# Attention scores from float32 q and k in four row tiles, in place of stacked bf16 parts

### What does this kernel compute?

```python
h = layernorm(x) * (1 + ca) + sa
Q, K, V = split(h @ qkv.T, 3)                 # each (4096, 256), 16 heads of 16
q, k = apply_rope(q), apply_rope(k)           # x * cos + rot(x) * sin
scores = einsum('bhsd,bhtd->bhst', q, k) / sqrt(16) * tril
scores = where(scores == 0.0, -inf, scores)
out = einsum('bhst,bhtd->bhsd', softmax(scores), v)
x = x + ga * (out @ wo.T)
...
```

### What does the change do?

q and k are no longer split. The rope is done as one product with cos and one of a second projection, whose weight rows are rotated by half a head, with sin; GpSimd adds the two. q and k of a group's heads lie in SBUF in float32, head h at partitions 32h to 32h+15 (q) and the 16 behind it (k); DMAs inside SBUF move k to q's partitions. The scores are float32 matmuls over 16 rows, the four heads in four row tiles. V is kept with a one behind each head, so that GpSimd copies nothing. The loops over steps, groups and projection blocks are written out. The layer norm of the projection now normalises on ScalarE. Excerpts:

```diff
-    m.values = sb("values", [P, NT, D])
+    m.values_flat = sb("values", [P, NT * NH * (DH + 1) + 16])[:, :]
...
+def move_k(m, eng, g, columns, sem):
+    for h in range(HG):
+        eng.dma_start(m.k_stack[32 * h:32 * h + DH, g, columns], m.qk[32 * h + DH:32 * h + 2 * DH, g, columns]).then_inc(sem, 16)
...
-                    dve.tensor_tensor(rolled[:, w, 0], low, cos, ALU.mult)
-                    dve.tensor_tensor(rolled[:, w, 1], high, sin, ALU.mult)
-                    dve.tensor_tensor(rolled[:, w, 2], high, cos, ALU.mult)
-                    dve.tensor_tensor(rolled[:, w, 3], low, sin, ALU.mult).then_inc(rolls, 1)
+                    dve.tensor_tensor(products[:, n % 3, 0], ps_p[:, n % 2, 0], tables[:, b % 2, 0], ALU.mult)
+                    dve.tensor_tensor(products[:, n % 3, 1], ps_p[:, n % 2, 1], tables[:, b % 2, 1], ALU.mult).then_inc(rolled, 1)
...
-                    pool.tensor_tensor(rest[:, tile], rot[:, tile], parts[:, tile, 0], ALU.subtract).then_inc(rests, 1)
...
-                    pool.tensor_tensor(parts[:, tile, 2], rest[:, tile], parts[:, tile, 1], ALU.subtract).then_inc(p3s, 1)
...
+                    pool.tensor_tensor(m.qk[:, g, columns(b)], products[:, n % 3, 0], products[:, n % 3, 1], ALU.add).then_inc(rotated, 1)
...
-            def project(w):
+            def project(g):
...
-                        at = w * D + half * P
+                        at = half * 2 * D + g * P
                         for k in range(KC):
-                            last = pe.matmul(ps_p[:, 2 * w + half], w_qkv[:, k, at:at + P], hT[:, s, k], start=k == 0, stop=k == KC - 1)
+                            last = pe.matmul(ps_p[:, n % 2, half], w_qkv[:, k, at:at + P], hT[:, b % 2, k], start=k == 0, stop=k == KC - 1)
...
-                    head = step.g * HG + 2 * pair + h
-                    last = pe.matmul(ps_s[:, (2 * step.slot + pair) % 3, h, step.w0:],
-                                     m.k_stack[:, bass.ds(head, 1), bass.ds(step.kt * P, P)].rearrange("p a n -> p (a n)"),
-                                     q_stack[:, step.j % 2, 2 * pair + h, step.w0:], start=True, stop=True)
+                    at = 32 * (2 * pair + h)
+                    last = pe.matmul(ps_s[:, u % 3, h, step.w0:], m.k_stack[at:at + DH, step.g, step.kt * P:step.kt * P + P],
+                                     m.qk[at:at + DH, step.g, step.j * BT + step.w0:step.j * BT + BT], start=True, stop=True,
+                                     tile_position=(at, 0))
...
-                    last = pe.matmul(ps_o[32 * h:32 * h + 32, step.j % 2, step.w0:], v_pad[:, step.slot, h],
+                    at = (step.kt * NH + step.g * HG + h) * (DH + 1)
+                    last = pe.matmul(ps_o[32 * h:32 * h + 32, step.j % 2, step.w0:], m.values_flat[:, at:at + 32],
                                      probs[:, step.slot, h, step.w0:], start=step.first, stop=step.last,
                                      tile_position=(0, 32 * h))
...
-                score(Step(0, 0, 0, 0), 0)
-                walk(pe, emit)
-                weigh_last_of_group_before(NG)
-                turn_over(NB - 1, NG * NB)
+                before = None
+                ahead = all_steps()
+                score(next(ahead), 0)
+                for step in all_steps():
+                    score(step, 1)
+                    for following in itertools.islice(ahead, 1):
+                        score(following, 0)
+                    if before is not None:
+                        weigh(before)
+                    if step.diag == 2 and step.block > 0:
+                        turn_over(step.block - 1)
+                    before = step
+                weigh(before)
+                turn_over(BLOCKS - 1)
...
-                pool.tensor_copy(v_pad[:, step.slot, :, 0:DH], src.rearrange("p a (h d) -> p (a h) d", h=HG)).then_inc(v_in, 1)
```

More of the change, by code:

```diff
@@ L4 @@
+import itertools
 from contextlib import ExitStack
@@ L36 @@
 BIG = 3e38
[L40 to L114, removed]
 class Store:
@@ L157, in allocate @@
     place_weights(m)
-    m.kload_first = ctx.enter_context(nc.semaphore("kload_first"))
-    m.kload_last = ctx.enter_context(nc.semaphore("kload_last"))
-    m.stored = [ctx.enter_context(nc.semaphore(f"stored{w}")) for w in range(4)]
+    m.k_moved = ctx.enter_context(nc.semaphore("k_moved"))
+    m.k_moved_last = ctx.enter_context(nc.semaphore("k_moved_last"))
     return m
@@ L343, in clear_slots, with staged @@
     m.zeroed_expected = 16 * fill.shape[0]
[L346 to L362, removed]
+def staged(stages, blocks=NB):
+    for t in range(blocks + max(skew for skew, _ in stages)):
+        for skew, stage in stages:
+            if 0 <= t - skew < blocks:
+                stage(t - skew)
@@ new lines, with __init__, statistics, deviation @@
+class Norm:
+    def __init__(self, m, sem, name, a):
+        self.m = m
+        self.stats = a.take(2, TT, 6)
+        self.mv = a.take(2, TT, 2)
+        self.var = a.take(2, TT)
+        self.scale = a.take(2, TT)
+        self.offset = a.take(2, TT)
+        self.st, self.averaged, self.prepared, self.scaled, self.normed = (
+            sem(f"{name}_{s}") for s in ("st", "averaged", "prepared", "scaled", "normed"))
+    def statistics(self, dve, b, tiles):
+        for t in range(TT):
+            last = dve.bn_stats(self.stats[:, b % 2, t], tiles[:, t])
+        last.then_inc(self.st, 1)
+        dve.wait_ge(self.st, b + 1)
+        for t in range(TT):
+            last = dve.bn_aggr(self.mv[:, b % 2, t], self.stats[:, b % 2, t])
+        last.then_inc(self.averaged, 1)
+    def deviation(self, pool, b):
+        s = b % 2
+        pool.wait_ge(self.averaged, b + 1)
+        pool.tensor_scalar(self.var[:, s], self.mv[:, s, :, 1], EPS, None, ALU.add).then_inc(self.prepared, 1)
+        pool.tensor_scalar(self.offset[:, s], self.mv[:, s, :, 0], -1.0, None, ALU.mult).then_inc(self.prepared, 1)
+        pool.wait_ge(self.prepared, 2 * b + 2)
+        pool.tensor_tensor(self.scale[:, s], self.var[:, s], self.m.mhalf[:], ALU.pow).then_inc(self.scaled, 1)
+        pool.wait_ge(self.scaled, 2 * b + 1)
+        pool.tensor_tensor(self.offset[:, s], self.offset[:, s], self.scale[:, s], ALU.mult).then_inc(self.scaled, 1)
+    def normalise(self, act, b, out, tiles):
+        s = b % 2
+        act.wait_ge(self.scaled, 2 * b + 2)
+        for t in range(TT):
+            last = act.activation(out[:, t], tiles[:, t], ACT.Identity, bias=self.offset[:, s, t:t + 1], scale=self.scale[:, s, t:t + 1])
+        last.then_inc(self.normed, 1)
@@ L382, in phase_project @@
         a = Carver(m.arena, m.project_at)
-        tables = a.take(2, 2, BT)
         x = a.take(2, TT, D)
-        xn = a.take(2, TT, D)
+        xn = a.take(TT, D)
         hT = a.take(2, KC, BT)
         w_qkv = m.w_qkv
[L388 to L392, removed]
+        a = Carver(m.arena2)
+        tables = a.take(2, 2, BT)
+        products = a.take(3, 2, BT)
+        sq = a.take(NG, BT, dt=BF16)
         sign = a.take(2, 2, D)
         size = a.take(2, 2, D)
[L395 to L400, removed]
         norms = a.take(NT)
@@ L423, in phase_project, with columns @@
         block = ctx.enter_context(nc.Block())
+        def columns(b):
+            return slice(b * BT, b * BT + BT)
         @block.sync
         def _(sp):
[L427 to L451, removed]
@@ L455, in _, with first_keys @@
+            def first_keys(b):
+                sp.wait_ge(rotated, NG * (b + 1))
+                for g in range(2):
+                    move_k(m, sp, g, columns(b), m.k_moved_last if b == NB - 1 else m.k_moved)
+            staged([(0, load_x), (1, load_tables), (3, first_keys)])
         @block.vector
         def _(dve):
[L457 to L478, removed]
-                last.then_inc(xns, 1)
@@ L481, in finish_modulation, with statistics @@
-            def finish_modulation(b, s, h):
-                if not (isinstance(b, int) and b == 0):
+            def statistics(b):
+                dve.wait_ge(x_in[b % 2], 16 * (b // 2 + 1))
+                ln.statistics(dve, b, x[:, b % 2])
+                if b == 0:
+                    dve.wait_ge(w_in, 16)
+                    dve.tensor_copy(bones, bones_f).then_inc(consts, 1)
+            def finish_modulation(b):
+                if b != 0:
                     return
@@ L517, in rotate @@
-            def rotate(w):
-                def stage(b, s, h):
-                    dve.wait_ge(rolls, 2 * b + w + 5)
-                    for half, op in enumerate((ALU.subtract, ALU.add)):
-                        tile = 2 * w + half
-                        dve.wait_ge(rests, 4 * b + tile + 1)
-                        dve.wait_ge(sqs, 4 * b + tile + 1)
-                        dve.tensor_tensor(rot[:, tile], rolled[:, w, 2 * half], rolled[:, w, 2 * half + 1], op).then_inc(rots, 1)
-                return stage
@@ L612, in _, with square, keep_v, stage @@
```

(224 more changed lines are left out.)

339 lines of the change are left out of this document (118 added, 221 removed).

### What does the profiler show before the change?

One profiled execution on the slowest core, in us unless ns is written; L12 is line 12 of the kernel. 1 busy time (PEld: TensorE's weight loads), 2 busy tenths in 40 slices (PEclk: granted clock), 3 DMA queues, 4 the chain that ended last, 5 costly groups with the idle time before them and its releaser, 6 DMA issues. The chain is left out here.

```text
span 2367.5 us, 39021 instructions
## 1 busy us (share of the span) xinstructions
PE 1999.8 (84%) x10196; PEld 853.3 (36%) x10349; DVE 1746.7 (74%) x2312; ACT 1350.1 (57%) x1697; POOL 657.4 (28%) x1113
## 2 busy tenths in 40 slices
PE   5786888888888888888878888758887599999997
PEld 4442222212222222222122222145564255777765
DVE  2875999998999989999989999846765454333332
ACT  0455888886888878888878888635654310111110
POOL 0563111112111111111121111124765255233333
PEclk8897999999999999999999999989999799999999
DMA  3353221102221203120222000081000034344341
GB/s 121 127 164 110 41 41 29 20 9 45 41 29 20 29 19 46 21 38 12 29 71 52 12 12 3 5 270 36 18 1 1 7 115 141 92 99 109 94 107 27
DMA packets 124658, 133.88 MB, mean 57 GB/s; under 512 B 35145, under 2 KB 118946, under 8 KB 123808
## 3 DMA queue, kind: packets, MB, share of 16 engines
q1 hardware_dynamic: 109920, 118.09, 20.0%
q0 software_dynamic: 14592, 14.08, 3.4%
HBM read 97.08 MB, written 50.63 MB: 62 GB/s over the span
## 5 line engine op out<-in xcount | busy, mean ns | idle before, releaser
L916 DVE SCALAR_TENSOR_TENSOR arena<-ps_s,arena 128x1024 f32<-128x1024 f32 (+3 forms) x1152 | 1229.0, 1128 | 85.2 <-ACT arena L888 62.6
L888 ACT ACTIVATE arena<-ps_s 128x1024 f32<-128x1024 f32 (+3 forms) x1152 | 1043.5, 951 | 280.4 <-PE ps_s L794 266.2
L794 PE MATMUL ps_s<-arena 128*128 128x512 bf16 (+3 forms) x2152 | 615.7, 368 | 173.4 <-DVE arena L916 98.4
L819 PE MATMUL ps_o<-arena 128*32 128x512 f32 (+3 forms) x4608 | 578.9, 575 | 16.6 <-POOL arena L952 16.2
L794 PEld LDWEIGHTS ps_s<-arena 128*128 (+1 forms) x2304 | 174.3, 97 | 840.3 <-issue 708.6
L947 POOL COPY arena<-values 128x64 f32 x576 | 134.3, 236 | 878.4 <-PE ps_o L819 865.4
L1870 ACT ACTIVATE arena<-g_ps_g 128x320 f32<-128x320 f32 (+1 forms) x96 | 41.9, 437 | 310.9 <-PE g_ps_u L1804 310.9
L2055 POOL DMA_INDIRECT out<-values,slot_ids x80 | 123.4, 1542 | 240.6 <-DVE values L2019 212.3
L1992 DVE TENSOR_TENSOR arena<-g_ps_u,arena 128x320 f32<-128x320 f32 (+1 forms) x96 | 47.2, 492 | 168.3 <-ACT arena L1870 168.3
L819 PEld LDWEIGHTS ps_o<-arena 128*32 128x32 f32 x4608 | 91.2, 108 | 197.3 <-issue 145.1
L952 POOL TENSOR_SCALAR_AFFINE_SELECT arena<-arena 128x512 f32<-128x512 f32 x128 | 81.2, 634 | 241.9 <-DVE arena L916 241.9
(11 more groups left out here) (196 smaller groups left out, 1679.7 us busy)
## 6 DMA issues: line engine op xcount, KB each, us to landing
arena<-parts_dram SPq DMA_DIRECT2D x320, 64.0 KB, 3.0
parts_dram<-arena SPq DMA_DIRECT2D x32, 384.0 KB, 3.2
arena<-parts_dram SPq DMA_DIRECT2D x24, 512.0 KB, 7.1
slots_in_dram<-in_empty_slots SPq DMA_DIRECT2D x10, 1040.0 KB, 20.7
arena<-slots_in_dram SPq DMA_DIRECT2D x16, 650.0 KB, 4.8
arena<-in_L_ffn_w_gate SPq DMA_DIRECT2D x16, 352.0 KB, 3.1
arena<-in_L_ffn_w_up SPq DMA_DIRECT2D x16, 352.0 KB, 3.7
arena<-in_L_attn_x SPq DMA_DIRECT2D x8, 512.0 KB, 3.7
```

Of the source, the lines that this page charges most:

```text
L794: last = pe.matmul(ps_s[:, (2 * step.slot + pair) % 3, h, step.w0:], m.k_stack[:, bass.ds(head, 1), bass.ds(step.kt * P, P)].rearrange("p ...
L819: last = pe.matmul(ps_o[32 * h:32 * h + 32, step.j % 2, step.w0:], v_pad[:, step.slot, h], probs[:, step.slot, h, step.w0:], start=step.fi ...
L888: act.activation(probs[:, step.slot, 2 * pair:2 * pair + 2, step.w0:], ps_s[:, (2 * step.slot + pair) % 3, :, step.w0:], ACT.Exp, scale=1. ...
L916: dve.scalar_tensor_tensor(p, ps_s[:, (2 * step.slot + pair) % 3, :, step.w0:], 0.0, p, ALU.not_equal, ALU.mult).then_inc(bank, 1)
```

### What were the times without the change?

| | |
|---|---|
| median of 3 runs | 2367.85 us (2367.06 to 2371.26) |
| the profiled execution | 2369.27 us, span 2367.5 us |
| busy, whole span | TensorE 84%, VectorE 74%, ScalarE 57%, GpSimd 28% |
| 45 to 208 us (projection and hand-over) | TensorE 114.63 us busy, VectorE 117.32, ScalarE 73.64, GpSimd 87.45; granted clock 0.84 |
| 208 to 1535 us (attention) | TensorE 1146.90 us busy, VectorE 1246.68, ScalarE 1055.69, GpSimd 208.75; granted clock 0.98 |
| TensorE's wait for the first keys or queries, ahead of 207.95 us | 12.87 us |

### What happened to the run time?

The edit cost 42.5% of the run time.

The changed kernel takes 3375.8 us (median of 8 runs, 3375.18 to 3377.33) against 2369.11 us before on the same chip (2366.31 to 2372.96): ratio 1.4249, 95% interval 1.4233 to 1.4264. The loss is 1,007 us.

The account below looks back on a forecast made before the run. The prediction took TensorE's path with float32 scores, no longer covered by vector work, to bound attention; +105 + 20 - 12 - 5, about 108 us lost, gave 2,475 us, range 2,385 to 2,630.

Parts of the forecast that it names:

- The step that failed: Attention scores: a float32 half of two heads takes about 1.0 us where bf16 took 0.60.
- The pace at full clock: Attention loop: TensorE's path grows from 4.6 to 5.4 us per two steps, 2.7 us a step, losing about 105 us.
- the 0.25 us that the prediction counted as spare: Attention before, two steps: the path through TensorE takes 4.6 us against 4.87 us of vector work.
- The small terms: Outside the attention pace: projection +20 us, no early fetch -12 us, v copies and loop branches -5 us.
- The projection: Projection: q and k products add some 60 us, GpSimd's 78 us of subtractions and the stores vanish; overlap leaves +20 us.
- The missing fetch of keys and queries: Before attention's first scores: no keys and queries are fetched, which returns 12 us.
- The v copies and loop branches: Without v copies and loop branches perhaps another 5 us goes.
- The other side: Attention: row tiles overlap across halves, VectorE keeps the pace, no loop gaps or fetch: 2,330 us; faster given 0.12.

### Why was the prediction right on the side and wrong on the size?

**The main cause: the granted clock of TensorE.** The prediction, 2,475 us, had the side right and a loss of 108 us; it was 1,007. Of these, 757 us come from a clock at half its full speed all through attention. Filling the 16 unused rows of every score product with zeros, with the same 9,344 matmuls over the same columns, raised the clock in attention from 0.50 (1.2 GHz) to 0.98 (nearly all at 2.4 GHz) and cut the kernel from 3375.8 to 2618.7 us. At one and the same clock the rows change no length: two heads took 1.13 us on 16 and on 32 rows at clock 1.00, and four heads 2.09 us on either at 0.50. That shows that the rows which the scores use decide the clock here, and the clock the 757 us. The added rows stream k's values against zeros, so whether the chip answers to rows addressed or to values moved, and whether anything between 16 and 32 rows would do, stays open.

**The step that failed.** The prediction said that a float32 half of two heads "takes about 1.0 us", from instructions of 128 rows in the projection, and took for granted that the clock of attention before (0.98) would stay. The length was nearly right at full clock, 1.13 us; the clock was not. At 0.50 two heads alone took 2.08 us (measured with full-array products between the halves), and the weighting, which the change does not touch in its shapes, went from 1.07 to 1.94 us. So a step took 4.17 us where 2.7 were forecast. A duration carries the clock it was measured at; an instruction of another shape may not keep it. That risk was not among those that the prediction named.

**The rival causes.** The low clock is no leftover of the pause at the phase boundary: with 12 us of full-array products ahead of the first score the clock was 1.00 when the scores began, 0.50 some 6 us later, and the kernel took 3388.9 us; and with 32 rows attention began at 0.50 and still rose to 0.98 on the mean. Nor does it take a pause to lose the high clock: with full-array products between the scores it fell from 1.00 to 0.50 around 1404 us with TensorE busy throughout. It isn't float32 alone: with bf16 scores, which leave out the low halves of q and k, the mean clock was 0.82 on 16 rows and 0.91 on 32. And the row tiles don't fail to overlap: four heads took 2.09 us, two alone 2.08 at the same clock.

**The pace at full clock: mechanism right, size short.** The prediction saw that with float32 scores the path from scores over the weighting, the next scores, the exponential and the vector operation would be longer than VectorE's work alone, 2.7 us a step. At full clock, with 32 rows, long rows of steps took 2.78 us each, with next to no gap on TensorE and pauses on VectorE. But the loss was put at 105 us, and attention there took 1,562 us against 1,325, 237 us more. The 2.7 us of long rows were set against 2.51 us, an average over all steps, narrow ones included. In long rows the kernel before took 2.34 us a step:

```profile
899.25 13.96 DVE L916 SCALAR_TENSOR_TENSOR arena<-ps_s,arena 128x1024 f32<-128x1024 f32 x12
904.61 1.06 PE L819 MATMUL ps_o<-arena 128*32 128x512 f32 x8
...
909.29 1.07 PE L819 MATMUL ps_o<-arena 128*32 128x512 f32 x8
```

That is two steps in 4.68 us. Twelve vector operations, recorded at 1.22 us each, took 13.96 us together, 1.16 each, since their records overlap. So vector work for two steps was some 4.65 us and not 4.87, and next to nothing of the 0.25 us that the prediction counted as spare was there. (2.78 - 2.34) x 480 full steps gives 211 of the 237 us; the other 26, by subtraction, would lie at the 96 narrow steps and the start. Taking the float32 passes away again (bf16, 32 rows) gave 2379.5 us, 239 us less, so with 32 rows this part is theirs. With the 757 us of the clock, that leaves some 11 us for the rest of the change. The split depends on the order: with bf16 scores the zeros saved only 43 us (2422.9, one run, to 2379.5), for there the clock differs less and VectorE sets the pace.

**The small terms agree.** The projection was put at +20 us: its last product ended at 214.17 us where it had ended at 195.08. The missing fetch of keys and queries was put at -12: TensorE's wait ahead of the first score fell from 12.87 to 2.48 us. Together the first scores came 8.7 us later (216.65 against 207.95 us). In the projection TensorE worked without a gap and at clock 1.00 for 145 us, where it had had gaps and 0.84 before, so most of the doubled products found room. The v copies and loop branches were put at -5 us: with scores in bf16 on 32 rows attention was 6 us shorter than before, but no run takes these two apart from the rest, so this agreement may be luck.

**The other side.** The prediction's way to 2,330 us was that the tiles overlap so well that VectorE keeps the pace. They do overlap across halves, but not always: at full clock scores of four heads took 1.34 us in one step and 2.37 us in the next. From the timeline the reason seems to be that VectorE frees the second half's buffer one operation (1.2 us) after the first's; it wasn't tried alone.

### What carries over to other kernels?

Before a busy TensorE phase gets matmuls over a part of the array's rows, ask what they do to the clock, and price every TensorE instruction of that phase at half speed too, the unchanged ones included. If the profile after shows unchanged instructions at nearly twice their length, look at the granted clock first; filling the idle rows with zeros is a cheap test and cost no TensorE instruction here. A small filler between row-tiled products can cost more than its own time, because it ends their overlap.

### What did the runs show of the hardware?

TensorE was busy for 2,318 of 2,323 us of attention and got clock 0.50 throughout; that its instructions never pause did not keep the clock here. The Trainium skill (TensorE: Matmul & The Clock Gate, "Why this matters for your kernels") advises to keep TensorE busy without a break for the high clock; this trace does not agree that this is enough.

Two bf16 products of 128 rows by 256 columns ahead of each half's scores, some 1.1 us of every 6.96, left the mean clock at 0.50 to 0.52 (500 to 3500 us), and cost 1,400 us: two heads then took 2.08 us alone, the time of four side by side. The Trainium skill (TensorE: Matmul & The Clock Gate, Part 3) says that matmuls in different row groups run concurrently; the 2.09 us for four heads agrees.
